# A graph-attention kernel: the logits spread over the nodes by TensorE's transpose form instead of a matmul

## The edit

In the loop, the matmul with the broadcast logit column as its stationary operand and the identity as its moving operand is issued in TensorE's transpose form, with the same two operands and the same destination. What is in PSUM afterwards is the same row of 128 logits on each of 125 partitions. Semaphores, order and all else are as before.

```diff
                         for u in range(G):
-                            mm = t.matmul(ps[0:PB, 4, u * P:(u + 1) * P], nlog[:, r, u:u + 1].to_broadcast([P, PB]), ident[:, :], start=True, stop=True)
+                            mm = t.transpose(ps[0:PB, 4, u * P:(u + 1) * P], nlog[:, r, u:u + 1].to_broadcast([P, PB]), ident[:, :])
                         if l == 0:
                             pe.wait_ge(s_sT_out, k - 1)
```

## The program it belongs to

```python
def _gatv2(x, src, dst, eattr, Wl, Wr, We, att, b, n):
    xl = x @ Wl
    xr = x @ Wr
    ee = eattr @ We
    xj = xl[src]
    h = jax.nn.leaky_relu(xj + xr[dst] + ee, SLOPE)
    logits = h @ att
    m = jax.ops.segment_max(logits, dst, n)
    ex = jnp.exp(logits - m[dst])
    denom = jax.ops.segment_sum(ex, dst, n)
    alpha = ex / denom[dst]
    out = jax.ops.segment_sum(xj * alpha[:, None], dst, n)
    return out + b
...
h = _gatv2(x, src, dst, eattr, Wl1, Wr1, We1, att1, b1, n)
h = _prelu(_bn_train(h, g1, beta1), a1)
h = _gatv2(h, src, dst, eattr, Wl2, Wr2, We2, att2, b2, n)
h = _bn_train(h, g2, beta2)
return _prelu(residual + h, a2)
```

## The kernel as it stood

| what | value |
|---|---|
| time, median of 3 (lowest to highest) | 3907.43 us (3906.66 to 3908.99) |
| the profiled execution: time, span | 3910.88 us, 3908.7 us |
| granted clock, mean | 0.95 |
| PE, PEld busy | 3428.4 us (88%), 2724.0 us (70%) |
| VectorE (DVE), ScalarE (ACT), GpSimd (POOL) busy | 2963.4, 2630.5, 1918.1 us |
| L889, matmul | 3520 records, 575.6 us, mean 286 ns |
| L889, weight load | 3520 records, 457.5 us, mean 186 ns |
| L901, transposes of 125 columns | 1760 records, 347.5 us, mean 279 ns |

### Profiler output for the unedited kernel

One profiled execution on the slowest core, in us unless ns is written; L12 is line 12 of the kernel. 1 busy time (PEld: TensorE's weight loads), 2 busy tenths in 40 slices (PEclk: granted clock), 3 DMA queues, 4 the chain that ended last, 5 costly groups with the idle time before them and its releaser, 6 DMA issues.

```text
span 3908.7 us, 96982 instructions
## 1 busy us (share of the span) xinstructions
PE 3428.4 (88%) x18582; PEld 2724.0 (70%) x18583; DVE 2963.4 (76%) x9953; ACT 2630.5 (67%) x9033; POOL 1918.1 (49%) x1958
## 2 busy tenths in 40 slices
PE   3899999999999999786999999999999734499994
PEld 3688888888888888475777777777777424366662
DVE  4488888888888888875999999999999878221112
ACT  1388888888888888524888888888888523111210
POOL 1166666666666664024777677776777023311110
PEclk9999999999999999898999999999999965699997
DMA  5255555555555554005555555555655091321215
GB/s 135 73 132 128 128 128 127 127 127 128 127 127 128 127 127 106 11 1 137 146 143 143 142 143 143 142 144 142 143 144 142 12 207 44 90 75 61 81 54 142
DMA packets 306982, 449.91 MB, mean 115 GB/s; under 512 B 53204, under 2 KB 244869, under 8 KB 306922
## 3 DMA queue, kind: packets, MB, share of 16 engines
q0 software_dynamic: 94336, 246.64, 25.9%
q1 hardware_dynamic: 212586, 202.64, 21.4%
HBM read 399.01 MB, written 49.76 MB: 115 GB/s over the span
## 4 chain that ended last, share of the span: by engine, by line
PE 19%; ACT 13%; issue 9%; DVE 6%; ACTq 2%; DVEq 1%; SPq 1%; DMA 1%; POOL 1%; POOLq 0%
PE ps L1009 6%; PE ps L999 5%; ACT ETs L722 4%; PE ps L879 3%; ACT Es L710 3%; ACT zs L704 2%; PE ps L913 2%; PE ps L889 2%; ACT resc L724 1%; ACT old_min L735 1%; ACT mpos L746 1%; ACTq L698 1%; DVE zs L1280 1%; POOL tok_buf L644 1%; DVE H L1464 1%
## 5 line engine op out<-in xcount | busy, mean ns | idle before, releaser
L630 POOL DMA_INDIRECT xj<-xl_table,src_step x1760 | 1697.2, 964 | 919.5 <-PE ps L879 557.0
L879 PE MATMUL ps<-xj,Es 128*125 128x256 f32 x3520 | 936.9, 388 | 62.7 <-ACT Es L710 61.0
L913 PE MATMUL ps<-XR,ST 128*128 x3520 | 926.5, 386 | 52.0 <-DVE ST L1293 33.2
L1280 DVE CUSTOM_DVE_ANT_0 zs<-zs,att_relu 128x256 f32<-128x256 f32 x1760 | 844.9, 480 | 11.5 <-ACT zs L704 9.6
L879 PEld LDWEIGHTS ps<-xj,Es 128*125 128x125 f32 x3520 | 599.2, 187 | 213.2 <-DVE H L1255 64.9
L913 PEld LDWEIGHTS ps<-XR,ST 128*128 128x128 f32 x3520 | 602.5, 191 | 121.8 <-issue 71.1
L1303 DVE TENSOR_TENSOR zs<-xj,ps 128x514 f32<-128x514 f32 x880 | 602.9, 685 | 11.4 <-PE ps L913 4.1
L704 ACT ACTIVATE zs<-zs 128x512 f32<-128x512 f32 x880 | 545.5, 620 | 88.7 <-issue 80.2
L889 PEld LDWEIGHTS ps<-ident,nlog 128*125 128x125 f32 x3520 | 457.5, 186 | 194.5 <-DVE nlog L1280 146.9
L889 PE MATMUL ps<-ident,nlog 128*125 128x128 f32 x3520 | 575.6, 286 | 6.8 <-DVE nlog L1280 6.1
L1271 DVE CUSTOM_DVE_ANT_0 mk<-mpos,ps,old_min 125x256 f32<-125x256 f32 x880 | 422.9, 481 | 148.9 <-PE ps L893 124.6
(11 more groups left out here) (241 smaller groups left out, 4347.2 us busy)
## 6 DMA issues: line engine op xcount, KB each, us to landing
dst_b<-dst_rows SPq DMA_DIRECT2D x880, 128.0 KB
xj<-xl_table,src_step POOLq DMA_INDIRECT x1760
XR<-in_L_ffn_w SPq DMA_DIRECT2D x16, 1024.0 KB, 7.7
ST<-ea_rows SPq DMA_DIRECT2D x880, 2.0 KB
xl_table<-XL SPq DMA_DIRECT2D x10, 1124.4 KB
tok_buf<-mpos SPq DMA_DIRECT2D x1, 7838.5 KB
XR<-tok_buf SPq DMA_DIRECT2D x8, 899.5 KB
y_tok<-mpos SPq DMA_DIRECT2D x1, 6144.0 KB
```

The lines of the kernel that those rows point to most:

```text
L630: g.indirect_dma_start(xj[:, s, u, :], None, xl_table[l], bass.IndirectOffsetOnAxis(src_step[:, u, k:k + 1], 0)).then_inc(s_xj[s], 16)
L879: mm = t.matmul(ps[0:PB, 6, 0:D], Es[:, s, u, :], xj[:, r, u, 0:D], start=u == 0, stop=u == G - 1)
L913: mm = t.matmul(ps[:, 2 * s + u, 0:W], ST[:, r, u * P:(u + 1) * P], XR[:, bass.ds(blocks[j], 1), :].rearrange("p o w -> p (o w)"), start=T ...
L1280: return v.tensor_tensor_reduce(zs[:, s, u, 0:D], zs[:, s, u, 0:D], att_relu[:, :], 1.0, zs[:, s, u, D:W], ALU.mult, ALU.add, nlog[:, r, u ...
```

## A guess before measuring

The prediction took the first layer to be bound by a loop between VectorE and TensorE, the second by VectorE. 3907 less 71 less a few gave about 3834 us, 8 in 10 between 3805 and 3878.

## Timing with the edit

The kernel now needs 2.3% less time.

The kernel with the transpose form takes 3818.49 us (median of 4 runs, 3818.36 to 3819.54) beside 3907.87 us before (median of 4, one run more than above): 89 us less, ratio 0.977, 95% interval 0.9758 to 0.9783. The profiled execution has a span of 3816.3 us at a mean granted clock of 0.949 (0.95 before).

The account below looks back on a forecast made before the run.

Parts of the forecast that it names:

- The passes of the spreading line (L889) in the first layer: First layer's loop between VectorE and TensorE: L889's passes and weight loads halve, four to two, saving 0.19 us per step.
- The steps that gain: First layer: only the 282 of 333 steps where VectorE waits gain, giving 71 us; over all 440 steps, 84 us.
- ScalarE as a cap near 83 us: First layer: ScalarE, the next limit, waits about 83 us for the minimum over 1390 us, capping the gain near there.
- The second layer: Second layer's loop: VectorE is busy 939 us of 1000, so little gain, 0 to 10 us, summed as "a few".
- The rival, a lower clock: Both loops: transposes might not hold TensorE's clock; a tenth of 2600 us slowed gives near 4090 us; slower given 0.04.

## Looking back

### Why the prediction was right, and where a term was off

**The main cause.** The fp32 matmul that spread the logits made two passes over TensorE with two weight loads; the transpose form makes one. (A pass is here one matmul record of the profile with its weight load.) This line stands in a loop of two engines: VectorE finishes the logits, TensorE spreads them, VectorE takes the minimum over them and only then goes on to the next logits. Two passes fewer per step shortened that loop in both layers, and the kernel went from 3907.87 to 3818.49 us. Two runs show it. With each transpose issued twice, so that four passes stand there again, the kernel took 3904.94 us beside 3904.47 us for the kernel before: the whole gain was gone. With the transpose form in the first layer alone it took 3839.98 us: about 64 of the gain's 89 us are the first layer's, the rest the second's. The prediction, 3834 us (3805 to 3878), had the direction and the mechanism; its size was 73 us where 89 came. That it came so near is in part luck: the first layer's loop gave 63 us where 71 were counted, the second's 31 us where "a few" were, and the two errors go opposite ways.

The Trainium skill, "FP8 and Floating Point Precision", section "TensorE Precision Notes", says that true fp32 takes four passes through the array. The trace doesn't show the four one by one: a matmul leaves two records (3520 for 1760 operations) and a transpose one (1760), each of about the same length (286 and 296 ns), and the starts put the matmul at twice the transpose (0.44 and 0.22 us for two).

**The passes of the spreading line (L889) in the first layer: right, a little small.** The prediction took the saving from another transpose line, 0.44 us for four records less 0.25 us for two, 0.19 us per step. Measured: 0.44 to 0.22 us for the group, and 3.01 to 2.79 us for a steady step, so 0.22 us.

**The steps that gain: the count was off.** It gave the saving to 282 of 333 steps, those that showed a wait, and got 71 us; the first layer gave 63 us. The loop is unrolled, eight steps to a turn. Five of the eight gained 0.22 us each, 60 us over the 55 turns of a layer. The three at the turn's edge took 9.87 us before and 9.82 after: one of them lost the 0.25 us, but the next took 0.17 us more. By the list of waits, VectorE there now waits for the weighted sums (20.2 us in 1000, in 42 turns) and the minimum for ScalarE's mask (9.2 us). A wait counted per step said where the line ends last, not what stands right behind it.

**ScalarE as a cap near 83 us: a limit there is, but it was not reached and was read from the wrong figure.** The prediction read ScalarE's listed wait for the minimum, 59.6 us in 1000 and 0.21 us in each of 282 steps, as all the room that ScalarE has. The first layer gained 63 us, so the cap was not reached; and with half of the sum of the edges' attributes (L893, right behind L889 on TensorE) taken out as well, the kernel went on to 3770.37 us, with 44 us less in the first layer's loop. Together that is 107 us, over the supposed cap. So the loop of VectorE and TensorE still held the step at 2.79 us after the change, though ScalarE's wait had all but left the list (9.7 us in 1000). The sign was in the timeline: from the end of L893 on TensorE to the start of the minimum it took 0.28 us after, as it had taken 0.29 us before (1202.12 + 0.50 to 1202.91), so the minimum was still released by it. ScalarE's own limit, as its starts show it, is 2.69 us a step, where most steady steps of the kernel with half of that sum stand: there its instructions follow each other without a gap. Its room before was thus 0.32 us in a steady step (3.01 to 2.69) and not 0.21; over 275 steady steps that is 88 us, so the figure of 83 was nearer than the reading behind it. The timeline before has the reason:

```profile
1202.12 0.50 PE L893 MATMUL ps<-Srow 128*125 128x3 f32 x4
...
1202.91 0.48 DVE L1271 CUSTOM_DVE_ANT_0 mk<-mpos,ps,old_min 125x256 f32<-125x256 f32 x1 [0.31 <-PE ps L893]
1202.97 0.36 ACT L710 ACTIVATE Es<-ps 128x250 f32<-128x250 f32 x1
...
1203.54 0.51 ACT L722 ACTIVATE ETs<-mk,new_min 125x256 f32<-125x256 f32 x1 [0.21 <-DVE new_min L1271]
```

The listed 0.21 us runs from the end of one record to the start of the next. From start to start it is 0.57 us (1202.97 to 1203.54), and 0.26 us where ScalarE is held by nothing: 0.31 us were lost.

**The second layer: this is the term that was mis-sized.** The prediction saw VectorE 939 us busy in 1000 us, TensorE waiting for the logits, and no wait of the minimum in the list, and counted 0 to 10 us. The second layer's loop gave 31 us: steady steps went from 2.61 us to between 2.48 and 2.54 us. The loop held there too, and the wait was hidden by overlap. The timeline of a steady step in the second layer, before:

```profile
2402.26 0.70 PE L889 MATMUL ps<-ident,nlog 128*125 128x128 f32 x4
...
2402.72 0.47 DVE L1255 SCALAR_TENSOR_TENSOR H<-H,resc,ps 125x256 f32 x1
...
2403.24 0.48 DVE L1271 CUSTOM_DVE_ANT_0 mk<-mpos,ps,old_min 125x256 f32<-125x256 f32 x1
```

and after:

```profile
2305.07 0.48 PE L889 MATMUL ps<-ident,nlog 128*125 128x128 f32 x2
...
2305.55 0.47 DVE L1255 SCALAR_TENSOR_TENSOR H<-H,resc,ps 125x256 f32 x1
...
2305.73 0.62 ACT L704 ACTIVATE zs<-zs 128x512 f32<-128x512 f32 x1
2305.93 0.47 DVE L1271 CUSTOM_DVE_ANT_0 mk<-mpos,ps,old_min 125x256 f32<-125x256 f32 x1
...
2306.38 0.49 DVE L1280 CUSTOM_DVE_ANT_0 zs<-zs,att_relu 128x256 f32<-128x256 f32 x1
```

Before, the minimum starts 0.52 us after the instruction ahead of it, 0.28 us after L889's end (2402.96), the same 0.28 us as in the first layer. After, it starts 0.38 us behind the one ahead, inside that one's 0.47 us: records of VectorE overlap by some 0.09 us when it runs through. So 0.05 us of visible gap was 0.14 us of lost time, the timeline names no releaser for a gap that short, and the list of waits had nothing. The Trainium skill, "Perfetto Trace Analysis", section "Optimizing Scalar/DVE Operations", says that part of a profiled latency overlaps with the next instruction; the trace agrees that there is an overlap, these 0.09 of 0.47 us.

After the change VectorE's starts follow each other without such a gap in the second layer's steps of 2.48 us (2303.45 to 2305.93). In those of 2.54 us it loses some 0.05 us to ScalarE: the reduction starts 0.45 us behind the minimum (2305.93 to 2306.38) in place of 0.40, and 0.03 us after ScalarE's Relu ends (2305.73 + 0.62). L889 is off the path: with one more pass per step taken from it in that layer the kernel took 3821.57 us, no less than 3818.49 us. So the second layer did have VectorE as its next limit, with ScalarE close by, only 0.07 to 0.13 us further on than its busy share made it look. That these two set the step there is read from their starts; no run made the work of either shorter.

**The rival, a lower clock, did not come.** The prediction gave some chance to a slower kernel, near 4090 us, in case transposes don't hold TensorE's clock as matmuls do. The granted clock is 1.00 in both layers' loops. The Trainium skill, "TensorE: Matmul & The Clock Gate", section "Part 4: PE-mode transpose", says that a transpose does not count for the clock as a matmul does; no run here shows the loops falling for that, beside the matmuls that stay in them.

### What to carry to other kernels

Where an fp32 matmul against the identity only moves or spreads values, the transpose form does it in half the passes and weight loads (1760 records for 3520 here); what that is worth is the group's start-to-start time (0.44 to 0.22 us here), on the steps where it stands on the path, not its busy time (198 us here, for 89 us of gain). Ask of a "full" engine whether its instructions start as close as they can: take the shortest spacing of the same two instructions elsewhere in the trace, and look for a fixed distance from another engine's end to this one's start (0.28 us here), which names the releaser of that one instruction where no idle time is listed. The limit of the step is then settled by taking work from one engine and seeing whether the step follows. In an unrolled loop, count the gain by position in the turn, since the steps at its edge have limits of their own.

### What was not expected of the hardware

A stationary operand that is one column read with a stride of zero costs no more in the transpose form than an ordinary one does: two passes hold TensorE for 0.22 us, beside 0.25 us for two of 125 columns (L901, 1204.09 to 1204.34). And the limits lie close together: after the change the first layer's steady step is 2.79 us by the loop of VectorE and TensorE, and 2.69 us by ScalarE once that loop is shortened further. In the kernel after, ScalarE without a listed gap in its steady steps was no proof that it set the step: 0.09 us a step were still free, between two records that overlap when nothing holds them.
